# Attention block: row split on GpSimd, score halves one place earlier, V ahead of the output projection, exponents three groups in a row

**Profiler page.** How to read it: one execution, slowest core, us unless ns; L and a number is a source line. 1 busy time by engine, 2 the same in 40 slices (tenths; PEclk the granted TensorE clock), 3 DMA queues, 4 the chain that set the end, 5 groups by cost and what they waited for, 6 DMA issues and landing times.

```text
span 1387.7 us, 37164 instructions
## 1 busy us (share of the span) xinstructions
PE 1324.7 (95%) x10948; PEld 1132.8 (82%) x10948; DVE 1090.6 (79%) x4824; ACT 945.0 (68%) x3316; POOL 599.9 (43%) x690
## 2 busy tenths in 40 slices
PE   4999999999999999999799999999999999999996
PEld 3888888888888888888588888888878888888885
DVE  4899999999999999999588788878766555555563
ACT  3898898889888888988565556554544445544443
POOL 4232233223223323321135455545547766655555
PEclk9999999999999999999799999999999999999998
DMA  1110110011001001100012222222447666666664
GB/s 57 26 28 14 27 27 22 19 26 27 15 26 26 23 19 27 26 15 18 9 52 98 86 73 89 94 78 79 137 85 121 128 114 106 103 107 101 102 105 62
DMA packets 66865, 83.10 MB, mean 60 GB/s; under 512 B 10192, under 2 KB 59760, under 8 KB 66544
## 3 DMA queue, kind: packets, MB, share of 16 engines
q0 software_dynamic: 32384, 47.29, 18.1%
q1 hardware_dynamic: 34288, 33.43, 8.9%
HBM read 33.94 MB, written 46.74 MB: 58 GB/s over the span
## 4 chain that ended last, share of the span: by engine, by line
PE 37%; DMA 5%; DVE 3%; issue 3%; POOL 1%; ACT 1%; POOLq 0%; ACTq 0%; DVEq 0%; SPq 0%
PE gate_ps L1210 9%; PE gate_ps L1138 6%; PE up_ps L1138 6%; PE out_ps L1150 5%; PE out_ps L1234 5%; DMA out<-silu,xs 4%; PE up_ps L1223 1%; POOL out L1039 1%; PE misc_ps L1110 1%; PE misc_ps L1103 1%; PE aux_ps L1196 1%; PE misc_ps L1196 1%; DVE xT L1545 0%; DVE hid_lo L1414 0%; PE aux_ps L1117 0%
## 5 line engine op out<-in xcount | busy, mean ns | idle before, releaser
L725 ACT ACTIVATE probs<-probs,neg_max 128x128 f32<-128x128 f32 x1024 | 396.4, 391 | 24.0 <-DVE recip L543 17.2
L1039 POOL DMA_INDIRECT out<-silu,xs x140 | 216.7, 1548 | 140.0 <-ACT silu L1688 107.3
L535 DVE CUSTOM_DVE_ANT_0 probs<-scores_ps,mask 128x128 f32<-128x128 f32 x1024 | 228.3, 281 | 11.2 <-issue 10.3
L725 ACT ACTIVATION_READ_ACCUMULATOR probs<-probs,neg_max 128x1 f32 x1024 | 194.3, 190 | 0.0
L1210 PE MATMUL gate_ps<-ffn_hi,xT 128*128 x560 | 193.1, 405 | 0.9 <-DVE xT L1545 0.9
L286 POOL TENSOR_TENSOR rstd<-var_eps,minus_half 128x2 f32<-128x2 f32 x32 | 23.2, 725 | 386.6 <-DVE var_eps L592 386.6
L405 PE MATMUL turn_ps<-ident,probs 128*128 128x128 f32 x1024 | 148.9, 278 | 6.4 <-ACT probs L725 3.8
L1688 ACT ACTIVATE silu<-out_ps 128x256 f32<-128x256 f32 x140 | 53.9, 385 | 129.6 <-DMA out<-silu,xs 106.9
L405 PEld LDWEIGHTS turn_ps<-ident,probs 128*128 128x128 f32 x1024 | 113.3, 141 | 26.9 <-issue 26.4
L394 PE MATMUL scores_ps<-kT,qT 32*128 32x256 f32 x1536 | 124.3, 293 | 6.4 <-issue 5.4
L1210 PEld LDWEIGHTS gate_ps<-ffn_hi,xT 128*128 128x128 f32 x560 | 105.3, 188 | 22.0 <-issue 1.3
(11 more groups left out here) (201 smaller groups left out, 3580.7 us busy)
## 6 DMA issues: line engine op xcount, KB each, us to landing
xs<-expert_rows SPq DMA_DIRECT2D x140, 132.0 KB, 2.3
out<-h SPq DMA_DIRECT2D x16, 512.0 KB
piece<-in_ffn_w SPq DMA_DIRECT2D x32, 144.0 KB
out<-silu,xs POOLq DMA_INDIRECT x140
expert_rows<-later_rows,slot_int POOLq DMA_INDIRECT x80, 2.4
probs<-in_attn_w SPq DMA_DIRECT2D x1, 1024.0 KB, 5.1
first_rows<-in_lora_a,idx_pair POOLq DMA_INDIRECT x64
first_rows<-in_emb,idx_pair POOLq DMA_INDIRECT x64, 2.8
```

Source lines behind the costliest of these rows:

```text
L535: last = nc.vector.tensor_tensor_reduce(probs[:, 4 * g + j, :], scores_ps[g][:, j * P:(j + 1) * P], mask[:], 1.0, NEVER, ALU.add, ALU.min, ...
L725: last = nc.scalar.activation(probs[:, j, :], probs[:, j, :], ACT.Exp, bias=neg_max[:, j:j + 1], scale=-1.0, accum_out=sums[:, j:j + 1])
L1039: nc.gpsimd.indirect_dma_start(out=out_d, out_offset=at, in_=silu[:, t % 2, D:2 * D], in_offset=None, compute_op=ALU.add).then_inc(result_ ...
```

**Old kernel.**

| | value |
|---|---|
| runs, median | 1383.9 us |
| profiled execution, its own time | 1389.43 us |
| its span | 1387.7 us |
| PE busy over the span | 95% |
| window 245 to 462 us (inside the attention block, 217 us): PE busy | 211.29 us |
| the same window: DVE busy | 202.71 us |
| the same window: ACT busy | 193.43 us |
| the same window: POOL busy | 63.10 us |
| the same window: `attn_r` rounding on DVE (L560), 22 times | 289 ns each |
| the same window: ACT before exponents, waiting for DVE's `recip` (L543), 10 times | 5.7 us |
| granted PE clock in that window | 1.00 of full speed |

**Task.**

```python
h = W[x] + 2.0 * (A[x] @ B)                       # embedding and low-rank part
n = layernorm(h)
q, k, v = heads(n @ Wq.T), heads(n @ Wk.T), heads(n @ Wv.T)
scores = where(causal, -inf, q @ k.T / 4)         # 16 heads, 128 x 128 each
attn = softmax(scores) @ v
h = h + attn @ Wo.T
h = h + ffn(layernorm(h))                         # router, 16 experts, a shared expert
```

**Modification.**

`split_attention` (the rounding of the attention rows and the remainder) leaves DVE's list for POOL's; on POOL the one for `b` also waits for the next rows to be normalised, and DVE now waits for the split before it overwrites `attn`. On PE, `scores(b, 1, 0)` moves from `body(i)` to the end of the body before, `scores(b, 1, 1)` moves from behind `turn_recip(a)` to behind `turn_probs(a, 2)`, `project_out(before)` moves behind both, and `project_v(i + 1)` goes ahead of `project_out(a)`. DVE and ACT lists are reordered to match; ACT now does exponents 0, 1 and 2 of the next sequence in a row, before it widens V. No arithmetic changes.

```diff
@@ -285,6 +285,15 @@
             pool.wait_ge(eps_added, pair + 1)
             nc.gpsimd.tensor_tensor(rstd[:], var_eps[:], minus_half[:], ALU.pow).then_inc(rstd_ready, 1)
 
+        def split_attention(n, rows_normed=0):
+            pool.wait_ge(attn_normed, n + 1)
+            need(pool, normed, rows_normed)
+            need(pool, out_done, n)
+            nc.gpsimd.tensor_copy(attn_r[:, 0, :], attn[:]).then_inc(attn_hi, 1)
+            pool.wait_ge(attn_hi, n + 1)
+            nc.gpsimd.tensor_tensor(attn_r[:, 1, :], attn[:], attn_r[:, 0, :].bitcast(F32),
+                                    ALU.subtract).then_inc(attn_lo, 1)
+
         def split_piece(i):
 
             at = bass.ds(i * PIECE, PIECE)
@@ -308,9 +317,11 @@
         gather(2)
 
         def body(i, roots=True, gathers=True):
+            split_attention(2 * i)
             split_piece(i)
             if roots:
                 root(i + 2)
+            split_attention(2 * i + 1, rows_normed=2 * (i + 3) if roots else 0)
             if gathers:
                 gather(i + 3)
 
@@ -457,6 +468,7 @@
         scores(0, 0, 1)
         lora(1)
         project_v(0)
+        scores(1, 1, 0)
 
         def body(i, first=False, following=True, after=True):
 
@@ -468,13 +480,13 @@
             else:
                 pe.wait_ge(turn_odd_out, 4 * i)
             turn_probs(a, 1)
-            scores(b, 1, 0)
             if following:
                 turn_x(i + 1)
+            pe.wait_ge(turn_even_out, 2 * a + 1)
+            turn_probs(a, 2)
+            scores(b, 1, 1)
             if not first:
                 project_out(before)
-            pe.wait_ge(turn_even_out, 2 * a + 1)
-            turn_probs(a, 2)
             if following:
                 project_k(i + 1)
             pe.wait_ge(turn_odd_out, 2 * a + 1)
@@ -482,7 +494,6 @@
             if first:
                 pe.wait_ge(a_out, 2)
             turn_recip(a)
-            scores(b, 1, 1)
             if following:
                 project_q(i + 1)
             attend(a, 0)
@@ -501,9 +512,9 @@
             if after:
                 pe.wait_ge(attn_normed, a + 1)
                 turn_a(i + 2)
+            if following:
+                project_v(i + 1)
             project_out(a)
-            if following:
-                project_v(i + 1)
             pe.wait_ge(turn_even_out, 2 * b + 1)
             turn_probs(b, 2)
             pe.wait_ge(turn_odd_out, 2 * b + 1)
@@ -516,6 +527,8 @@
             if after:
                 lora(i + 2)
             attend(b, 1)
+            if following:
+                scores(b + 2, 1, 0)
 
         body(0, first=True)
         for i in range(1, PAIRS - 2):
@@ -552,15 +565,8 @@
             dve.wait_ge(attn_done, n + 1)
             nc.vector.tensor_copy(recip_rows[:], attn_ps[:, D:2 * D]).then_inc(recip_rows_out, 1)
             dve.wait_ge(recip_rows_out, n + 1)
+            need(dve, attn_lo, n)
             nc.vector.tensor_tensor(attn[:], attn_ps[:, 0:D], recip_rows[:], ALU.mult).then_inc(attn_normed, 1)
-
-        def split_attention(n):
-            dve.wait_ge(attn_normed, n + 1)
-            need(dve, out_done, n)
-            nc.vector.tensor_copy(attn_r[:, 0, :], attn[:]).then_inc(attn_hi, 1)
-            dve.wait_ge(attn_hi, n + 1)
-            nc.vector.tensor_tensor(attn_r[:, 1, :], attn[:], attn_r[:, 0, :].bitcast(F32),
-                                    ALU.subtract).then_inc(attn_lo, 1)
 
         def low_a(pair):
             dve.wait_ge(a_hi, pair + 1)
@@ -664,17 +670,18 @@
 
         def body(i, first=False, following=True, after=True):
             a, b, before = 2 * i, 2 * i + 1, 2 * i - 1
+            mask_scores(b, 0)
             if following:
                 low_x(i + 1)
+            mask_scores(b, 1)
+            invert_sums(a)
             copy_turned(a, 1)
-            mask_scores(b, 0)
             if not first:
                 add_attention(before)
-            invert_sums(a)
-            mask_scores(b, 1)
+            mask_scores(b, 2)
+            turn_recip(a)
             copy_turned(a, 3)
-            turn_recip(a)
-            mask_scores(b, 2, 3)
+            mask_scores(b, 3)
             if following:
                 low_q(i + 1)
                 low_k(i + 1)
@@ -685,14 +692,13 @@
                 ln_spread(nc, dve, ln, 0)
 
             norm_attention(a)
-            split_attention(a)
+            if following:
+                mask_scores(b + 1, 0, 1)
             copy_turned(b, 1)
-            if following:
-                mask_scores(b + 1, 0, 1)
+            invert_sums(b)
             if after:
                 low_a(i + 2)
             add_attention(a)
-            invert_sums(b)
             copy_turned(b, 3)
             turn_recip(b)
             if following:
@@ -703,7 +709,6 @@
             norm_attention(b)
             if after:
                 norm(i + 2)
-            split_attention(b)
             if following:
                 mask_scores(b + 1, 3)
 
@@ -779,13 +784,13 @@
         high_a(1, 0)
         exponents(0, 0)
         exponents(0, 1)
+        exponents(0, 2)
         widen_v(0, 0)
         widen_v(0, 1)
 
         def body(i, following=True, after=True):
             a, b = 2 * i, 2 * i + 1
             copy_turned(a, 0)
-            exponents(a, 2)
             if following:
                 high_x(i + 1)
             exponents(a, 3)
@@ -795,9 +800,8 @@
                 high_k(i + 1)
                 high_q(i + 1)
             exponents(b, 1)
-
+            exponents(b, 2)
             copy_turned(b, 0)
-            exponents(b, 2)
             exponents(b, 3)
             if after:
                 high_a(i + 2, a + 1)
@@ -805,9 +809,9 @@
             if not following:
                 ln_norm(nc, act, ln, 0, ln["first_rows"])
             if following:
-                exponents(b + 1, 0)
+                for g in range(3):
+                    exponents(b + 1, g)
                 widen_v(i + 1, 0)
-                exponents(b + 1, 1)
                 widen_v(i + 1, 1)
 
         body(0)
```

More of the change, by code:

```diff
@@ L503, in body @@
                 turn_a(i + 2)
-            project_out(a)
             if following:
                 project_v(i + 1)
+            project_out(a)
             pe.wait_ge(turn_even_out, 2 * b + 1)
@@ L687, in body @@
             norm_attention(a)
-            split_attention(a)
-            copy_turned(b, 1)
             if following:
                 mask_scores(b + 1, 0, 1)
+            copy_turned(b, 1)
+            invert_sums(b)
             if after:
```

**Estimate beforehand.** PE was taken to set the attention block's pace, 20.22 us a pair with holes and a floor of 19.0. Saving 0.6 us in each of 32 pairs gives 1384 - 19 = 1365 us, range 1352 to 1384.

**Outcome.** The kernel needs nearly the same time, 0.37% more.

The changed kernel took 1389.59 us, the median of 4 runs (1383.65 to 1390.69), beside 1383.6 us for the kernel before: a ratio of 1.0037, 95% interval 1.0021 to 1.0052. In a second comparison on another occasion it took 1386.58 us (10 runs) beside 1385.16 us (25 runs), 1.0009, interval 0.9988 to 1.0030. So it is level or a little slower, not 19 us faster. The profiled execution took 1383.65 us at a span of 1381.9 us, the fastest of the first four, while the profiled one of the kernel before took 1389.43 us, more than any of its four runs (1382.23 to 1385.48).

The account below looks back on a forecast made before the run.

Parts of the forecast that it names:

- The hole of 0.2 us ahead of the k projection: On PE, each k projection waits 0.20 to 0.22 us for DVE's low x; a moved score half was to cover it.
- The 0.6 us behind the q projection: PE's wait for low q and k, 1.53 us start to start against 0.92; forecast to stay.
- VectorE sheds 1.4 us a pair: DVE loses two splits a pair, 2 x (0.29 + 0.43) us, and reaches low x and the masks sooner.
- GpSimd takes 1.1 to 1.3 us for a split, and V ahead covers it: POOL's split time, estimated from 0.81 us for a 288-column remainder; V ahead of the output projection covers it.
- ScalarE loses most of its 0.57 us of waiting for recip: ACT gets sequence b's scores earlier and should lose most of its 0.57 us a pair of waiting.
- The strongest way to the other side: ACT's copies held up and low x late behind two masks: 0.3 us more a pair, 1394 us; slower given 0.14.
- The size, 0.6 us a pair: Expected saving per attention pair of 20.22 us, 19 us in 32 pairs; 1.2 us a pair estimated idle.

**Why the prediction was wrong.**

The forecast was 1365 us, 0.6 us off each of 32 pairs of sequences. The kernel came out level to 0.4% slower: 1389.59 us beside 1383.6 us, and 1386.58 beside 1385.16 us in the second comparison.

**Main cause.** Putting V's projection ahead of the output projection opened a new wait on TensorE. The output projection ends about 1.2 us later in the pair (2.55 us after the transpose of the low-rank rows begins, in place of 1.33); behind it, one after the other and in the same PSUM bank, come ScalarE's high part of the transposed low-rank rows, VectorE's low part and VectorE's addition to h, and only then may TensorE transpose the reciprocals. This chain was there before: from the end of the output projection to the transpose of the reciprocals 2.18 us passed, and V's 1.4 us of matmuls, together with the eight transposes behind them, filled them. Now V stands ahead, the chain takes 1.41 us, and the eight transposes alone do not fill it: they were followed by that one after 1.57 us start to start where it had been 0.92 us. With one swap, the next half of the scores ahead of that transpose so that 0.9 us of work stands in the wait, the pair fell from 19.97 to 19.49 us and the kernel took 1365.97 us.

**Second part of the loss.** With the new hole came a loss of clock. In some pairs the granted clock fell from 1.00 to 0.50 (2.4 to 1.2 GHz) for about 7 us, starting 2.6 to 2.8 us after the late transpose began, and such a pair took 22.9 us in place of 19.97. One profile has two such pairs, another three. Three of them cost 8.9 us, and the shorter pair gives 30 x 0.25 = 7.5 us: in that execution the whole gain is gone, which fits the 1.4 us between the medians of the second comparison. The 6 us of the first comparison are more than this explains, and its slower executions left no profile. With the output projection put back ahead of V, the hole stood elsewhere (ahead of that projection), the pair was no shorter (20.02 us), no pair was long, and the time was 1381.31 us against 1386.58 us. The Trainium skill, "TensorE: Matmul & The Clock Gate", section "What's actually happening", says that the clock is gated by how busy the engine has been of late; the traces agree in that, in the steady part of the attention block, the clock fell only behind this hole. They do not show why a hole of this size counts here and not in its other places, nor whether the length of the pair has a part in it: the arrangements without long pairs have pairs of 20.22, 20.02, 20.07 and 19.49 us.

Point by point:

- *The hole of 0.2 us ahead of the k projection closes.* Right. A score half and an output projection now stand in the wait, and the k projection starts at once.
- *The 0.6 us behind the q projection stay.* Right: 1.54 us from the transposes to the scores, 1.53 before.
- *VectorE sheds 1.4 us a pair.* Right: 13.2 us less busy in a window of 217 us, which holds about 10.7 pairs, 1.2 us each. I counted it as a help in general. With the output projection first, the splits on VectorE made TensorE wait 0.5 us a pair for the masks, and on GpSimd they made its output projection wait 0.48 us longer: 20.07 and 20.02 us a pair. So the relief is worth about half a microsecond a pair, but only where GpSimd's own time is covered and nothing else holds TensorE.
- *GpSimd takes 1.1 to 1.3 us for a split, and V ahead covers it.* Size right (1.12 us), and it is covered. **This is the step that failed:** I took V's place for free and priced only the wait that it closes. Whoever waits for the end of the output projection was not followed, though the kernel's code shows it: `high_a(i + 2, a + 1)` waits for that projection, and the transpose of the reciprocals for `a_out` (the low part of a) and `added` (the addition to h). What it brought was a wait of 0.65 us a pair and, in both profiles, the long pairs behind it.
- *ScalarE loses most of its 0.57 us of waiting for recip.* That wait is gone, but ScalarE now waits 0.93 us a pair ahead of the high part of a, for the same late projection. Neither wait set the pace; with the hole closed, ScalarE kept up at 19.49 us.
- *The strongest way to the other side: ScalarE's new waits or a late low part of x, 1394 us.* In the first comparison the time was near (1389.59 us), but by luck, for the mechanism was another: low x, which the diff puts behind one further mask and not two, was on time, and three groups of exponents in a row held up nothing at 19.49 us a pair.
- *The size, 0.6 us a pair.* With the swap the change is worth 20.22 - 19.49 = 0.73 us a pair, so the size forecast was sound, if a little low. Of that the hole took 0.48 us, and the clock took about the rest in the execution with three long pairs.

**What to carry to other kernels.**

Moving work ahead of a wait delays what stood behind it. Before pricing it, list every semaphore that the delayed instruction raises and follow each to the next place where the bottleneck engine waits; a buffer or PSUM bank with several users in a row makes that chain long. Ask too what the moved work was hiding where it stood: here V's projection was the cover of a chain that nobody saw. Where a hole can't be closed, look at what independent work stands just behind the wait: one swap of two entries in TensorE's list was worth 20 us here. And where steady-state pitch and measured time disagree, read the granted clock in fine windows: a mean of 0.98 hid pairs that took 15% longer.

**What the runs showed of the hardware that was not expected.**

The clock fell in a stretch where TensorE was busy by the profile in every microsecond but one: 0.53 us of idling, about 2.7 us before the fall, was all that the windows of 1 us show. The kernel before has a hole of the same size in another place (behind the q projection) and in its profile lost no clock to it in the steady part. The falls keep a distance: the late transposes ahead of them began at 267.94, 390.77 and 513.74 us, 122.8 and 123.0 us apart, six pairs each (five of 19.97 us and a long one), and in the other profile the clock fell at 149 and 272 us. What sets this distance is not settled. Over whole runs the mean granted clock tells the arrangements apart better than the time does: 0.978 to 0.987 in the changed kernel's 14 runs, 0.987 to 0.992 in the 24 of the three variants without this hole, 0.986 to 0.994 in the 25 runs of the kernel before. It does not count the falls, though: it was 0.984 both in the profile with two long pairs and in that with three.

GpSimd's two instructions beside VectorE's work showed no contention: VectorE's masks took 284 ns against 281 ns and its copies of transposed scores 665 ns against 685 ns. The Trainium skill, "GPSIMD Engine Reference", section "Key points", warns that the two engines share their ways into SBUF and contend where a VectorE instruction runs in a mode with two ports or has two inputs in SBUF. The masks and the copies read the scores from PSUM and at most one operand from SBUF, so they are not what it warns of; no run here shows that contention.
